# An edge-attention pass whose batch chain is split behind the scans, the next batch's scores and scans standing inside it

**Trace summary.** The page is one execution under the profiler, slowest core; times in us unless marked ns, Lnnn a source line. Parts: engine busy times, 40 slices in busy tenths (PEclk is TensorE's granted clock), DMA queues, the critical chain, the costliest instruction groups (busy, mean ns, idle before and its releaser), DMA issues. The chain is left out here.

```text
span 11050.4 us, 158440 instructions
## 1 busy us (share of the span) xinstructions
PE 6917.7 (63%) x38250; PEld 5159.2 (47%) x38251; DVE 5417.1 (49%) x13204; ACT 2028.4 (18%) x4970; POOL 4120.6 (37%) x3788
## 2 busy tenths in 40 slices
PE   8744444437987777774846666666479334444598
PEld 4333333323655555542724444444367324444466
DVE  4443333334237777764156666666501573444433
ACT  6522222212211111111211111111222000000133
POOL 0048888810015555531034333434110106666300
PEclk9867766767987777776967666767689556666699
DMA  4269988831335555541434444444232432222100
GB/s 137 67 145 167 168 167 168 156 78 43 157 126 156 155 156 156 155 120 48 117 95 133 127 124 128 133 127 132 63 117 93 135 116 87 85 84 85 48 11 17
DMA packets 642138, 1266.80 MB, mean 115 GB/s; under 512 B 111675, under 2 KB 405564, under 8 KB 630788
## 3 DMA queue, kind: packets, MB, share of 16 engines
q0 software_dynamic: 316112, 743.57, 27.9%
q1 hardware_dynamic: 325684, 520.10, 15.3%
HBM read 1013.38 MB, written 249.87 MB: 114 GB/s over the span
## 5 line engine op out<-in xcount | busy, mean ns | idle before, releaser
L1927 POOL DMA_INDIRECT rows<-l_kv,index_staged x1728 | 1707.6, 988 | 2479.6 <-DVE messages L2191 1537.9
L1046 POOL DMA_INDIRECT gcn_sums<-out,target x806 | 1317.4, 1634 | 285.6 <-issue 147.2
L2018 PE MATMUL sum<-messages,hot 128*128 128x260 f32 (+1 forms) x3456 | 1133.6, 469 | 223.1 <-DVE sums L2135 130.8
L864 POOL DMA_INDIRECT rows<-l_h,index_staged x806 | 766.1, 950 | 941.7 <-ACT index_staged L850 470.5
L1997 PE MATMUL q<-queries,spread 128*128 x5184 | 1050.6, 395 | 50.7 <-DVE spread L2102 38.0
L885 PE MATMUL sums<-hot,rows 128*128 128x128 f32 x3224 | 574.5, 347 | 679.0 <-issue 273.5
L1064 PE MATMUL g<-same,hot 128*128 128x128 f32 x1612 | 325.0, 391 | 900.1 <-DVEq L1113 754.3
L2018 PEld LDWEIGHTS sum<-messages,hot 128*128 128x128 f32 x3456 | 718.6, 225 | 363.5 <-DVE sums L2135 143.9
L885 PEld LDWEIGHTS sums<-hot,rows 128*128 128x128 f32 x3224 | 532.5, 256 | 721.0 <-issue 313.5
L1997 PEld LDWEIGHTS q<-queries,spread 128*128 128x128 bf16 x5184 | 711.1, 140 | 335.8 <-issue 58.2
L1064 PEld LDWEIGHTS g<-same,hot 128*128 128x128 f32 x1612 | 312.4, 301 | 924.7 <-issue 924.7
(11 more groups left out here) (454 smaller groups left out, 12436.3 us busy)
## 6 DMA issues: line engine op xcount, KB each, us to landing
window<-gcn_rows SPq DMA_DIRECT2D x806, 128.0 KB
rel<-slot_rel SPq DMA_DIRECT2D x216, 256.0 KB
l_kv<-stage SPq DMA_DIRECT2D x26, 2048.0 KB
src_row<-in_src_row SPq DMA_DIRECT2D x62, 832.0 KB
first_part<-in_L_ffn_first SPq DMA_DIRECT2D x32, 1030.0 KB
rows<-l_kv,index_staged POOLq DMA_INDIRECT x1728
edge_attr<-in_attr SPq DMA_DIRECT2D x124, 208.0 KB
lanes<-src_lane_row SPq DMA_DIRECT2D x62, 416.0 KB
```

Of the source, the lines that this page charges most:

```text
L864: pool.indirect_dma_start(out=rows[:, u, j, :], out_offset=None, in_=table, in_offset=bass.IndirectOffsetOnAxis(ap=staged[:, u, j:j + 1], ...
L1046: pool.indirect_dma_start(out=copies[m], out_offset=bass.IndirectOffsetOnAxis(ap=target[:, u, j:j + 1], axis=0), in_=out[:, u, j, :], in_o ...
L1927: pool.indirect_dma_start(out=rows[:, u, j, :], out_offset=None, in_=table, in_offset=bass.IndirectOffsetOnAxis(ap=staged[:, u, j:j + 1], ...
L2018: ins = pe.matmul(sum_ps[g % 2][:, 0:W], hot[:, u, j, :], messages[:, u, j, :, :].rearrange("p h d -> p (h d)"), start=r == 0, stop=r == R ...
```

**Starting point.**

| what | value |
|---|---|
| median of three runs | 11048.71 us |
| profiled execution, its own time | 11051.97 us |
| its span in the profile | 11050.4 us |
| TensorE matmul busy | 6917.7 us (63%) |
| VectorE busy | 5417.1 us (49%) |
| GpSimd busy | 4120.6 us (37%) |
| ScalarE busy | 2028.4 us (18%) |
| VectorE busy from 3600 to 4800 us (4-head pass) | 906.34 us |
| VectorE busy from 6300 to 7500 us (8-head pass) | 756.42 us |
| one multiplication / one weighing (two per batch), VectorE | 0.67 us / 1.22 us |
| one reduction / one spread / one addition to the sums, VectorE | 2.28 us / 0.47 us / 0.42 us |

**Reference program.**

```python
# layer 2 (layer 1: 4 heads, typed queries, keys and values, no edge bias)
score = jnp.einsum('ehd,ehd->eh', Q[dst], K[src]) / np.sqrt(HD)
score = score + jax.nn.relu(efeat @ W1 + b1) @ W2 + b2
m = jax.ops.segment_max(score, dst, num_segments=n)
ex = jnp.exp(score - m[dst])
denom = jax.ops.segment_sum(ex, dst, num_segments=n)
alpha = ex / denom[dst]
out = jax.ops.segment_sum(alpha[:, :, None] * V[src], dst, num_segments=n)
```

**Modification.** Each engine's list for a batch now begins at the join, and the reduction, the scans, the turning of scores and ends and the one-hot copies of the next batch stand inside it. VectorE's spread is made three batches ahead and two of the four multiplications two batches ahead. TensorE's queries go through three PSUM banks in turn instead of four, and the fourth holds half of what shared the bank `small`. The first batch is primed ahead of the loop and the last batch's last two sums stay behind it. The core of the diff:

```diff
-    TURN = 6
+    TURN, QUERY_BANKS = 6, 3
...
-        q_ps = [ph.ps(f"q{n}", [P, RUN, D]) for n in range(GROUPS)]
+        q_ps = [ph.ps(f"q{n}", [P, RUN, D]) for n in range(QUERY_BANKS)]
...
-        bank = ph.ps("small", [P, 512])
-        s_ps, bias_ps, top_ps = bank[0:R, 0:P], bank[:, P:P + R], bank[:, P + 64:P + 64 + R]
-        ends_ps, joins_ps, change_ps = bank[0:1, 2 * P:2 * P + 2 * R], bank[0:R, 3 * P:3 * P + 2], bank[:, 3 * P + 8:3 * P + 8 + H]
+        early, late = ph.ps("early", [P, 512]), ph.ps("late", [P, 512])
+        s_ps, bias_ps, ends_ps = early[0:R, 0:P], early[:, P:P + R], early[0:1, 2 * P:2 * P + 2 * R]
+        top_ps, joins_ps, change_ps = late[:, 0:R], late[0:R, P:P + 2], late[:, 2 * P:2 * P + H]
...
-                def batch(t, first, left):
-                    b, u = number(t), t[1] % 2
-                    keep_hot(t, 0)
-                    keep_hot(t, 1)
-                    if not first:
-                        act.wait_ge(joined, b)
-                        act.activation(ends[0:1, 0, :, 0], merged[0:1, 0, :, B], ACT.Copy).then_inc(ends_out, 1)
+                def keep_ends(t):
+                    b = number(t)
                     act.wait_ge(ends_full, b + 1)
                     lasts, firsts = (ends_ps[:, n * R:(n + 1) * R].rearrange("o (j h) -> o h j", h=H) for n in range(2))
                     act.activation(ends[0:1, 0, :, 1:], lasts, ACT.Copy).then_inc(ends_out, 1)
                     act.activation(ends[0:1, 1, :, 1:], firsts[:, :, ::-1], ACT.Copy).then_inc(ends_out, 1)
+
+                def batch(t, first, left):
+                    b, u = number(t), t[1] % 2
+                    after = later(t, 1)
+                    act.wait_ge(joined, b + 1)
+                    act.activation(ends[0:1, 0, :, 0], merged[0:1, 0, :, B], ACT.Copy).then_inc(ends_out, 1)
...
+                    if left:
+                        keep_hot(after, 0)
+                        keep_ends(after)
+                        keep_hot(after, 1)
...
-                    pe.wait_ge(rescaled, b)
...
-                def batch(t, first, left):
-                    b, u = number(t), t[1] % 2
-                    before = later(t, -1)
-                    if not first:
-                        add_up(before, 0)
-                        add_up(before, 1)
-                    turn_hot(t, 0)
-                    pe.wait_ge(scored, b + 1)
+                def turn_scores(t):
+                    pe.wait_ge(scored, number(t) + 1)
                     pe.sem_inc(turning, 1)
-                    pe.transpose(s_ps, sc[:, u, :, :].rearrange("p j h -> p (j h)"), k.ident[:, :]).then_inc(s_full, 1)
-                    turn_hot(t, 1)
-                    if not first:
-                        add_up(before, 2)
-                    pe.wait_ge(scanned, b + 1)
+                    pe.transpose(s_ps, sc[:, t[1] % 2, :, :].rearrange("p j h -> p (j h)"), k.ident[:, :]).then_inc(s_full, 1)
+
+                def turn_ends(t):
+                    pe.wait_ge(scanned, number(t) + 1)
                     pe.sem_inc(turning, 1)
                     pe.transpose(ends_ps[:, 0:R], run[:, P - 1:P], k.ident[0:R, 0:R])
                     pe.transpose(ends_ps[:, R:2 * R], top[:, 0:1], k.ident[0:R, 0:R]).then_inc(ends_full, 1)
+
+                def batch(t, first, left):
+                    b, u = number(t), t[1] % 2
+                    before, after, second = later(t, -1), later(t, 1), later(t, 2)
                     pe.wait_ge(joined, b + 1)
                     pe.sem_inc(turning, 1)
-                    left_part, right_part = (joins[0:1, n, :, :].rearrange("o i h -> o (i h)") for n in range(2))
-                    for n, part in enumerate((left_part, right_part)):
-                        ins = pe.matmul(joins_ps[:, n:n + 1], part, one[0:1, :], start=True, stop=True)
+                    for n in range(2):
+                        ins = pe.matmul(joins_ps[:, n:n + 1], joins[0:1, n, :, :].rearrange("o i h -> o (i h)"), one[0:1, :],
+                                        start=True, stop=True)
                     ins.then_inc(joins_full, 1)
                     if not first:
-                        add_up(before, 3)
+                        add_up(before, 2)
                     pe.wait_ge(share_out, b + 1)
                     pe.sem_inc(turning, 1)
                     pe.matmul(change_ps, hot[0:1, u, 0, :], share[0:1, :], start=True, stop=False)
                     pe.matmul(change_ps, hot[0:1, u, 0, :], less[0:1, :], start=False, stop=True).then_inc(change_full, 1)
+                    if left and bias is not None:
+                        turn_bias(after)
+                    if left > 1:
+                        queries(second, 0)
                     pe.wait_ge(topped, b + 3)
                     pe.sem_inc(turning, 1)
                     pe.transpose(top_ps, top[:, :], k.ident[0:R, 0:R]).then_inc(top_full, 1)
+                    if not first:
+                        add_up(before, 3)
                     if left > 1:
-                        for g in range(GROUPS):
-                            queries(later(t, 2), g)
-                    if left and bias is not None:
-                        turn_bias(later(t, 1))
+                        queries(second, 1)
+                    if left:
+                        turn_hot(after, 0)
+                        turn_scores(after)
+                    if left > 1:
+                        queries(second, 2)
+                    if left:
+                        turn_ends(after)
+                        turn_hot(after, 1)
+                    add_up(t, 0)
+                    add_up(t, 1)
+                    if left > 1:
+                        queries(second, 3)
+
...
-                dve.sem_inc(q_out, GROUPS)
+                dve.sem_inc(q_out, QUERY_BANKS)
...
-                    before, after = later(t, -1), later(t, 1)
-                    reduce(t)
-                    if not first:
-                        add(before, 0)
-                    scan_chunks(t)
-                    if left:
-                        multiply(after, 0)
-                        multiply(after, 1)
+                    before, after, second = later(t, -1), later(t, 1), later(t, 2)
                     join_chunks(t)
-                    if not first:
-                        add(before, 1)
                     if left:
                         multiply(after, 2)
+                        multiply(after, 3)
                     raise_tops(t)
                     if left:
-                        multiply(after, 3)
-                    if left > 1:
-                        spread_out(later(t, 2))
+                        reduce(after)
+                    lower(t)
                     if not first:
                         add(before, 2)
-                    lower(t)
-                    if not first:
                         add(before, 3)
                     rescale(t)
+                    if left:
+                        scan_chunks(after)
                     weigh(t)
+                    if left > 1:
+                        multiply(second, 0)
+                        multiply(second, 1)
+                    if left > 2:
+                        spread_out(later(t, 3))
+                    add(t, 0)
+                    add(t, 1)
...
```

More of the change, by code:

```diff
@@ L1857, in attention_pass @@
             ph.sem(n) for n in ("share_in", "share_out", "change_full", "lowered", "exp_out"))
-        weighted, summed, added, rescaled, chained = (
-            ph.sem(n) for n in ("weighted", "summed", "added", "rescaled", "chained"))
+        weighted, summed, added, rescaled, chained, linked = (
+            ph.sem(n) for n in ("weighted", "summed", "added", "rescaled", "chained", "linked"))
         cleared, turning, loading = ph.sem("cleared"), ph.sem("turning"), ph.sem("loading")
@@ L1974, in _ @@
                     stage((0, u))
+                keep_hot((0, 0), 0)
+                keep_ends((0, 0))
+                keep_hot((0, 0), 1)
                 batches(act, batch)
@@ L1996, in queries @@
                         for m in range(3):
-                            ins = pe.matmul(q_ps[g][:, r, :], spread[:, u, g * RUN + r, :], qs[:, bass.ds(tile, 1), m, :],
+                            ins = pe.matmul(q_ps[(t[1] * GROUPS + g) % QUERY_BANKS][:, r, :], spread[:, u, g * RUN + r, :], qs[:, bass.ds(tile, 1), m, :],
                                             start=m == 0, stop=m == 2)
@@ L2061, in batch @@
                     pe.transpose(top_ps, top[:, :], k.ident[0:R, 0:R]).then_inc(top_full, 1)
+                    if not first:
+                        add_up(before, 3)
                     if left > 1:
-                        for g in range(GROUPS):
-                            queries(later(t, 2), g)
-                    if left and bias is not None:
-                        turn_bias(later(t, 1))
[L2068 to L2072, removed]
+                        queries(second, 1)
```

(49 more changed lines are left out.)

**Effect.** The edit cost 1.5% of the run time.

| what | before | after |
|---|---|---|
| median of the runs on one chip | 11051.4 us (8 runs) | 11210.45 us (7 runs) |
| ratio, 95% interval | | 1.0149 (1.0137 to 1.0160) |
| profiled execution, its own time / its span | 11051.97 / 11050.4 us | 11210.92 / 11209.3 us |
| VectorE busy in the whole span | 5417.1 us | 5404.4 us |
| batch in the 4-head pass (1200 us / batches in the window) | 15.6 us | 1200/66 = 18.2 us |

The change is slower by 159 us in the spans. The two passes went opposite ways: the 4-head pass lost 2.6 us in each of 108 batches (281 us), the 8-head pass won 1.17 us (127 us); 281 - 127 = 154 us is the difference, all but a few us.

What follows compares the result with a forecast made beforehand. VectorE's in-order list was taken to set the batch, with DMA issuing limiting the 8-head pass: 11,049 - 160 - 335 = 10,554 us, plus some 40 us of leftover waits, gave 10,590 us, between 10,400 and 10,800.

Steps and rivals of the forecast that it cites:

- the reduction, over 2 us of work, covers the lowering's wait of 1.6 us: VectorE, 4-head pass: next batch's reduction ahead of the lowering covers its wait; about 1.5 us per batch, 160 us gained.
- In the 8-head pass weighing, multiplications, spread and additions hide the join's wait of 3.5 us: VectorE between scan and join: about 5 us of work hides most of the wait; 3.1 us per batch, about 335 us.
- The DMA-issuing queue, 15.4 to 16.0 us per batch, sets a floor: 8-head pass: issuing bias rows, penalties and relation row limits the gain; batch taken as 16.2 us.
- Gathers and relation rows have enough slack: Both loads get less slack under the change, which was expected to suffice; no size given.
- The way to a slower end, three query banks making the multiplications wait: TensorE hands queries over late; four multiplications wait 2.7 us per batch, ending about 11,310 us; chance of slower 0.06.
- The additions' waits of 1.2 us stay, with small new gaps: VectorE, 4-head pass: waits before additions, mostly register loads, stay; small gaps appear where two additions follow each other directly.

Runs made afterwards that it cites:

- the kernel with all three moves: Changed kernel with weighing directly behind the lowering, gather index staged right behind the exponential, first two sums ahead of the turned ends: 11,425.79 us, ratio 1.0203.

**Why the prediction was wrong.**

The change was forecast at 10,590 us and took 11,210 us, against 11,051 us before. The main cause: a batch is a loop through the gathers, and the change lengthens it. While the gathered rows move, TensorE's completions reach their waiters late (the turned maxima 5.5 us, median of the 4-head window), until some 12 us after the first gather; the lowering waits for one of them, the weighing for the lowering, and the next gather for the weighing. In the 4-head pass the change put an addition and two scans between lowering and weighing (1.82 to 3.64 us) and the staging of the gather's index behind ScalarE's copies (weighing to first gather 2.02 to 2.63 us): 15.6 us became 18.2 us. Another 0.6 us between first gather and lowering (11.55 to 12.13 us) no run explains. With half the gathers left out the lowering's wait fell from 3.6 to 0.16 us and the time to 10,538 us, on a chip where the kernel before took 11,074 us.

- *The step that failed: the reduction, over 2 us of work, covers the lowering's wait of 1.6 us.* It treated the wait as a length. It was a point in time, fixed by the gathers: VectorE was ready earlier and waited longer, 3.6 us, and what had been moved behind that point was then added to the loop. Expected 1.5 us less per batch, measured 2.6 us more.
- *In the 8-head pass weighing, multiplications, spread and additions hide the join's wait of 3.5 us.* That held: 0.5 us was left. The wait was the same hold, on TensorE's turned chunk ends (known 3.8 us late, median), and the change took it off the join. But the hold then caught the lowering (0.7 to 2.1 us) and the bias addition (0.9 us). The batch came to 18.2 us, not 16.2: 1.2 us gained instead of 3.1.
- *The DMA-issuing queue, 15.4 to 16.0 us per batch, sets a floor.* It was not reached; both passes stood at 18.2 us, a sign of one common loop. Nor is it a fixed length: the eight bias-row issues took 11.4 us (median) before and 8.1 us after the change.
- *Gathers and relation rows have enough slack.* Their landing did, in the change; that the gathers' start closes the loop was missed. With the index staged ahead of the copies alone, the kernel took 11,061 us on a chip where the kernel before took 11,204 us: beside the change's run on the first chip 0.6 to 0.75 us per batch came back there, and the batch fell to 17.2 and 17.35 us.
- *The way to a slower end, three query banks making the multiplications wait:* it ended slower, but not this way; four multiplications together wait 0.7 us in 66 batches.
- *The additions' waits of 1.2 us stay, with small new gaps:* 1.8 us, of which 0.8 us is a wait for TensorE's sums that wasn't there before.

TensorE's clock is no part of it: in the windows from 3600 and from 6300 us its granted clock was 0.73 and 0.69 before, 0.77 and 0.78 after, between its levels of 1.2 and 2.4 GHz.

How far the scans' place counts by itself is shown only in part. With staging and scans both moved back, beside the change on one chip, the 4-head batch fell from 18.46 to 17.20 us, 0.77 us of it between lowering and weighing; in the 8-head pass a wait of 3.0 us at the raise took it back, and the whole gained 127 us of 330 forecast. With the weighing right behind the lowering, the staging first and TensorE's first two sums ahead of the turned ends, the lowering hardly waited, but in the 8-head pass the hold caught the turned one-hots, for which VectorE's spread then waited 5.1 us per batch, and the kernel took 11,426 us on a chip where the kernel before took 11,204 us. What holds the completions back stays open; only that it goes with the gathers is shown.

**What to carry to other kernels.**

Before covering a wait with other work, find out whether it is a length or a point in time: follow it from the engine named to what else runs then, and compare its end, not its length, with the start of a DMA in several batches. Where a transfer's buffer is freed by the work behind the wait, everything between the wait's end and that release is on the loop, small steps on other engines (an index copied) included. Take from this stretch first, and then look at which step the hold catches next.

**What the runs showed of the hardware.**

- TensorE's completions can lag far behind its issue: the turned maxima, issued at 4215.79 us, were known at 4221.50 us, and eight completions came in 1.4 us after a silence of 5.9 us. With half the gathers the same turn was known 0.01 us (median) after its modelled end, against 5.5 us with all of them.
- In the same stretches the DMA-issuing queue slows too: several register operations that take 0.05 us elsewhere took 0.68 to 0.70 us (6831.8 to 6836.8 us, kernel before).
- The Trainium skill, SBUF — State Buffer, "Who interferes with whom", says that "DMA never contends with a compute engine". By it the gathers would hold up nothing of TensorE's; the traces show its turned maxima known 5.5 us late with all gathers and 0.01 us with half, so the measurement decides here, while which path is shared no run shows.
- The relation row's load (256 KB) was not what came late: its packets had moved 2.9 us (median) after its issue in the changed kernel, and 3.0 us in the kernel with all three moves, where the gathers follow it closely.
- The same kernel differed by 1.7% between chips (11,051 to 11,235 us before), and the change's ratio differed too (1.0149 and 1.0059).
